# A fused attention and feed-forward layer: the residual input in pieces during attention, later maxima transposed between the first scores, and unread matmuls in four places

## The diff under test

The residual input is no longer loaded in one piece after the stores of a strip, but in four pieces, behind the last four of the seven chunks that are loaded during attention. The transposition of the later maxima moves between the two parts of the first quad's scores, and on ScalarE the negation moves ahead of the second exponential. A new function `keep_busy` issues f32 products of 128 columns whose result nobody reads: three after each of the first two quads of scores, and three ahead of each of two second-layer products of the feed-forward.

```diff
             load_x_chunk(i + 2, c)
+            if c >= NK - NQ:
+                load_residual(i, c - NK + NQ)
-    def load_residual(i):
-        sp.dma_start(x_res[0:C, :], x_queries[i, :, :]).then_inc(xres_loaded, 16)
+    def load_residual(i, f):
+        cols = slice(f * N, f * N + N)
+        sp.dma_start(x_res[0:C, cols], x_queries[i, :, cols]).then_inc(xres_loaded, 16)
...
-    load_residual(0)
     sp.wait_ge(ln_xc, NL)
...
         store(i)
-        load_residual(i + 1)
         load_valid(i + 2)
         stack_max(i + 1)
+    for f in range(NQ):
+        load_residual(STRIPS - 1, f)
     store(STRIPS - 1)
...
+    def keep_busy(bank, n):
+        for _ in range(n):
+            mm(ps[0:C, bank, 0:128], center[:, :], ident[:, :], start=True, stop=True)
...
         scores(i, q, 0)
-        scores(i, q, 1)
         if q == 0:
             pe.wait_ge(ln_xn, nth(i + 1, NL, NL))
             transpose_maxima(i, 1)
+        scores(i, q, 1)
+        if q < LAG:
+            keep_busy(O_BANK[0], 3)
...
         if 0 <= t - 3 < NQ - 1:
+            if t >= 4:
+                keep_busy(F_XC[0], 3)
             ffn_output(i, t - 3)
...
             banks = S_BANKS[part]
+            if q == 0 and part == 1:
+                maxima(i, 1)
             activation(...ACT.Exp).then_inc(exp_done, 1)
-        if q == 0:
-            maxima(i, 1)
...
-    dve.wait_ge(xres_loaded, 16 * nth(i, 1, 1))
+    dve.wait_ge(xres_loaded, 16 * nth(i, NQ, NQ))
```

## The program it belongs to

```
x = x + conv_attention(layernorm_channels(x))    # qkv, scores + rel. position, softmax, values, projection
t = to_tokens(x)
y = q_acc(einsum(q_mul(layernorm(t)), q_mul(W1)) ) + q_mul(b1)   # fp8e5 products, fp16 sums; hidden 384
t = t + qlinear(relu(y), W2, b2)
out = from_tokens(t)
```

## The kernel as it stood

| what | before |
|---|---|
| median of 3 runs (lowest, highest) | 6612.52 us (6602.06, 6618.13) |
| the profiled execution | 6596.54 us, span 6594.7 us |
| busy PE, DVE, ACT, POOL | 5486.0 (83%), 5117.1 (78%), 3705.1 (56%), 2127.7 us (32%) |
| mean granted TensorE clock | 0.919 |
| DMA from issue to landing: residual input (768 KB), one chunk of the strip (192 KB) | 5.8 us, 2.5 us |
| centre product of 512 columns in f32 (two records) | 1.02 us |

### One profiled run, no edit

One profiled execution on the slowest core, in us unless ns is written; L12 is line 12 of the kernel. 1 busy time (PEld: TensorE's weight loads), 2 busy tenths in 40 slices (PEclk: granted clock), 3 DMA queues, 4 the chain that ended last, 5 costly groups with the idle time before them and its releaser, 6 DMA issues.

```text
span 6594.7 us, 232861 instructions
## 1 busy us (share of the span) xinstructions
PE 5486.0 (83%) x92944; PEld 3607.1 (55%) x92944; DVE 5117.1 (78%) x8688; ACT 3705.1 (56%) x5618; POOL 2127.7 (32%) x1804
## 2 busy tenths in 40 slices
PE   4888888888888888888788887888887888888887
PEld 2655655655655555556455565555555555555555
DVE  4787787777787777777778778777787787777777
ACT  3555555555555555555555555555555555555555
POOL 0232342332332332332323323233233232332333
PEclk8989989989899989899899899999999999899998
DMA  3434434344344344344344443444434434344342
GB/s 75 76 73 86 75 76 85 73 80 80 74 83 77 76 82 77 74 83 77 70 76 76 80 76 75 81 73 82 77 75 81 76 73 84 70 82 77 75 81 51
DMA packets 358638, 506.64 MB, mean 77 GB/s; under 512 B 93864, under 2 KB 270585, under 8 KB 351650
## 3 DMA queue, kind: packets, MB, share of 16 engines
q1 hardware_dynamic: 357794, 492.95, 41.0%
HBM read 133.62 MB, written 50.33 MB: 28 GB/s over the span
## 4 chain that ended last, share of the span: by engine, by line
PE 57%; issue 15%; DVE 14%; ACT 7%; DMA 3%; SPq 1%; POOL 1%; DVEq 1%; ACTq 0%; POOLq 0%
PE ps L371 16%; PE ps L554 6%; DVE mx L1037 6%; PE ps L586 6%; PE ps L636 5%; PE ps L580 4%; PE ps L510 4%; PE ps L388 4%; DMA q_stack<-nm 3%; PE ps L656 3%; DVE arena L1016 2%; PE ps L395 2%; DVE r L1119 2%; PE ps L560 2%; PE ps L677 2%
## 5 line engine op out<-in xcount | busy, mean ns | idle before, releaser
L1059 DVE TENSOR_TENSOR arena<-arena 128x704 f16<-128x704 f32 (+1 forms) x1024 | 1113.9, 1126 | 371.3 <-ACT arena L875 365.4
L1193 POOL TENSOR_TENSOR arena<-arena 128x448 f16<-128x448 f32 (+1 forms) x1024 | 1232.7, 1226 | 420.4 <-ACT arena L875 417.5
L875 ACT ACTIVATE arena<-ps 128x1152 f32<-128x1152 f32 (+1 forms) x1024 | 944.3, 968 | 672.5 <-PE ps L554 638.4
L1203 POOL TENSOR_TENSOR z<-y,bq 96x512 f16<-96x512 f16 x256 | 285.2, 1114 | 3209.1 <-ACT y L926 3200.0
L1037 DVE TENSOR_REDUCE mx<-ps 128x3 f32<-128x432 f32 x2048 | 1113.0, 600 | 203.7 <-PE ps L510 196.4
L848 ACT CAST arena<-ps 96x512 f16<-96x512 f32 (+2 forms) x1216 | 726.4, 603 | 915.8 <-PE ps L371 883.3
L1016 DVE TENSOR_TENSOR arena<-ps,arena 96x512 f16<-96x512 f32 (+2 forms) x1216 | 787.8, 670 | 411.7 <-ACT arena L848 411.2
L554 PE MATMUL ps<-q_stack,k_stack 128*128 128x64 f16 x12288 | 579.5, 213 | 347.5 <-issue 212.4
L510 PEld LDWEIGHTS ps<-k_stack,q_stack 106*64 106x64 f16 x12288 | 421.2, 112 | 784.2 <-DVE mx L1037 540.1
L510 PE MATMUL ps<-k_stack,q_stack 106*64 106x144 f16 x12288 | 652.8, 237 | 178.6 <-DVE mx L1037 125.4
L586 PE MATMUL ps<-v_main,arena 128*64 128x33 f16 x24576 | 673.4, 189 | 92.3 <-issue 91.5
(11 more groups left out here) (131 smaller groups left out, 11498.1 us busy)
## 6 DMA issues: line engine op xcount, KB each, us to landing
q_stack<-arena SPq DMA_DIRECT2D x1920, 64.0 KB, 2.3
k_stack<-arena SPq DMA_DIRECT2D x1152, 99.0 KB, 4.2
x_in<-in_x_strips SPq DMA_DIRECT2D x390, 192.0 KB, 2.5
x_res<-in_x_queries SPq DMA_DIRECT2D x64, 768.0 KB, 5.8
y_strips<-y_sb SPq DMA_DIRECT2D x256, 192.0 KB, 2.2
q_stack<-arena SPq DMA_DIRECT2D x768, 48.0 KB
v_left<-v_tmp SPq DMA_DIRECT2D x512, 51.0 KB, 1.9
x_in<-in_x_strips SPq DMA_DIRECT2D x65, 36.0 KB, 1.7
```

What stands on the lines that cost most here:

```text
L875: activation(p32[q % NPS][:, cols].rearrange("p (b n) -> p b n", b=len(banks)), ps[:, banks[0]:banks[0] + len(banks), 0:H * 64], ACT.Exp). ...
L1059: tt(p_lo[q % NPS][:, cols], p32[q % NPS][:, cols], hi[:, cols], ALU.subtract).then_inc(plo_dve, 1)
L1193: tt(p_lo[q % NPS][:, cols], p32[q % NPS][:, cols], hi[:, cols], ALU.subtract)\
```

## On the chip

The kernel now needs 1.2% less time.

The changed kernel takes 6528.56 us as the median of 4 runs (6515.55 to 6539.93), against 6608.99 us before (4 runs, 6602.06 to 6618.13). The ratio is 0.9883 with a 95% interval of 0.9871 to 0.9896: 1.2% faster, about a third of the 3.4% that was forecast, and outside the stated range.

The account below looks back on a forecast made before the run. Late row maxima were taken to hold up the scores, with ScalarE's last LayerNorm cast the next limit. Saving 3.5 us in each of 63 strips (220 us) plus 10 us net from the fills gave 6385 us, range 6300 to 6490.

Parts of the forecast that it names:

- Step 1: Between strips: TensorE's 3.72 us idle before the scores is the maxima transfer waiting behind the residual input; 2.2 us go.
- Step 2: Whole kernel: the saving of 3.5 us, read from one strip's timeline, holds in each of 63 strips, 220 us.
- Step 3: Attention: the residual input loads there in four pieces, where the DMA engines are lightly used; no cost was counted.
- Step 4: Attention: the wait for the later maxima, about 2 us per strip, goes; VectorE can use about 1.3 us of it.
- Step 5: Attention and feed-forward: unread products cost little, three about 0.77 us; the clock returns about 0.5 us per strip; 10 us net.
- slow case: All twelve unread products on the path (3.1 us per strip, 195 us), maxima still late: near 6790 us; slower had 0.04.

## Afterwards

### Why the prediction was wrong

**The main cause of the measured 1.2%** is the unread matmuls, and not the loads or the order that came with them. Alone they made the kernel 1.7% faster (6475.5 us against 6591.2), and the change without them was 0.3% slower (ratio 1.0032). They act in two ways. Their instructions move TensorE's second loop over the strips, whose closing branch took 3.48 us in the mean before and takes 0.36 us after, 97 us in 31 strips; and their work keeps TensorE's clock up. With the products narrowed from 128 to 8 columns, at the same places of the code, the kernel had a ratio of 0.9955 to before instead of 0.9883, with the mean clock at 0.912 instead of 0.957. That the place of the code has an effect by itself was shown by moving the loop alone: 24 unread products, run once ahead of it in the kernel before, brought the branch to 0.90 us and the ratio to 0.993. In the traces, the long branch has a packet of the instruction queue starting within it in 30 of 31 rounds, and the short one in none. The steps, each as the ratio of two measured ratios, multiply to the whole:

| step | ratio | us |
|---|---|---|
| residual input in four pieces | 1.0109 | +72 |
| later maxima between the first scores | 0.9924 | -51 |
| unread products of 8 columns (place of the code, their own time) | 0.9923 | -51 |
| the same, 128 columns (the clock, their longer time) | 0.9928 | -48 |
| all | 0.9883 | -78 |

Each is uncertain by 0.2 to 0.3% either way, and they hold in this order. With the unread products already in place, the first two steps together cost 0.6% (0.9883 / 0.9827) instead of 0.3%.

**Step 1: the 3.7 us gap before the scores is a small transfer waiting behind the large residual one, and 2.2 us of it go in every strip.** Wrong, and this is the step that failed. The gap was the loop's closing branch, which waited for code: in the strip that was read the branch took 3.54 us against a gap of 3.72 us, and the maxima had landed 1.5 us before the scores began. With the residual moved away alone, the maxima did land earlier, 6.7 us ahead of the scores instead of 2.9, but the branch still took 3.4 us and the kernel became 72 us slower. Two things in the tables before could have warned. The waits put down to "issue" were 112 for 212.4 us, whose mean of 1.9 us does not fit 3.7 us in each of 63 strips. And "issue" means that no event the profile shows ended the wait, whereas a landing of maxima would have been named, as it was in the same table, in a line of its own with 123.8 us.

**Step 2: one strip stands for 63.** Wrong. The strip that was read is in the second loop. In the first loop the gap was 0.67 us in the mean, so there was nothing to save at this place; the stage ahead of the scores went from 18.02 to 17.33 us there and from 20.68 to 17.63 us in the second loop.

**Step 3: the pieces of the residual cost nothing, since the DMA engines are lightly used in attention.** Wrong: loaded in pieces with nothing else changed, they made the kernel 1.1% slower. Code is also loaded by DMA, in packets of 16 KB on the instruction queue, one about every 4 us in attention. The timeline of the changed kernel shows such a stall in the middle of a run of products without any wait in the program:

```profile
4192.51 0.29 PE L587 MATMUL ps<-v_left,arena 128*64 128x132 f16 x4
4192.64 0.24 PE L593 MATMUL ps<-v_main,arena 128*64 128x33 f16 x5
4194.56 0.34 PE L593 MATMUL ps<-v_main,arena 128*64 128x33 f16 x11 [1.68 <-issue]
```

Among the trace's DMA packets, one of the instruction queue ends at 4193.30, and the products go on 1.26 us later. Over all gaps of TensorE above 0.2 us that have no wait in the program, the middle half ends 1.3 to 1.5 us after such a packet, in all kernels that were run. With the residual in pieces alone these gaps grew from 2.1 to 2.4 us per strip in the first loop and from 2.5 to 3.1 us in the second, some 28 us in all. The Trainium skill, Runtime: NRT & Kernel Launch, section "Instruction fetch mechanics", says that the sequencer loads code in blocks of 16 KiB through its own DMA queue, and that a taken branch whose target is not at hand stalls for a fetch. The packets of 16 KB and the branch of 3.5 us with such a packet inside it agree with this; its remark that the fetch is otherwise hidden by the pace of issue does not hold in this attention stage, where the gaps come to 2 to 3 us per strip.

A second part is clock. Before, the projection ran at full clock in every strip. With the pieces alone, 14 strips had it at half clock for a part, and it took some 18 us longer in them than in as many others. One such stretch of the changed kernel (5 us windows: busy PE, PEld, DVE, ACT, POOL, granted clock, DMA share, GB/s), after gaps of 1.74 and 0.60 us in attention:

```profile
785.00:790.00 5.00, 4.14 (x137) 3.86 (x138) 4.46 (x8) 1.83 (x2) 2.91 (x3) 0.72 0.33 109
790.00:795.00 5.00, 5.00 (x110) 3.77 (x109) 3.94 (x8) 1.86 (x3) 3.00 (x3) 0.50 0.04 8
795.00:800.00 5.00, 5.00 (x111) 3.95 (x111) 2.51 (x6) 1.14 (x2) 0.00 (x0) 0.50 0.00 0
800.00:805.00 5.00, 5.00 (x34) 2.71 (x29) 2.42 (x5) 1.67 (x3) 0.00 (x0) 0.58 0.01 3
805.00:810.00 5.00, 4.93 (x28) 2.92 (x27) 4.80 (x8) 3.72 (x9) 0.00 (x0) 1.00 0.40 62
```

TensorE is busy throughout the three middle windows, at 1.2 GHz in two of them and in most of the third, and this strip's projection took 16.5 us instead of about 11.3. The two parts overlap, and at least 26 us of the 72 are not accounted for. That the pieces hold up the code packets is argued from the place and the growth of the gaps; it was not isolated, and the packets of the instruction queue took no longer themselves (1.06 us in the mean in attention, against 1.08 to 1.09 before). So the cause of this loss stays open.

**Step 4: the wait for the later maxima goes, worth 1.3 us per strip (82 us).** The wait went, from 123.8 to 7.5 us in the changed kernel, but the size was off: with the pieces in place, the new order alone was worth 0.8%, 51 us. These came in the second loop alone, 1.6 us per strip; the first loop lost its wait too and got no shorter. There the changed kernel has 60.8 us of "issue" in 29 waits at the transposition, ahead of the second part of the scores:

```profile
362.73 0.27 PE L520 MATMUL ps<-ident,mx 128*96 128x128 f32 x1 [2.06 <-issue]
```

The program waits there for the LayerNorm of the strip after, but that had ended 1.3 to 2.1 us earlier in each of these waits. Nearly all of them end 1.3 to 1.5 us after a packet of the instruction queue, and before the change the scores idled as long at the same place, 2.0 us in the mean of the first loop. So this is a wait for code too, and not a cost of the new order.

**Step 5: the unread products cost almost nothing and return about 0.5 us per strip by the clock.** Off on both sides. The row that was taken for the clock after a wait of the feed-forward (0.50) lies in attention, just after TensorE had waited 1.37 us for an exponential and 1.86 us for the maxima. In attention they delay real work. Three of them were put at 0.77 us, which is their time at full clock. In this timeline of the changed kernel they take 1.60 us at half clock, and the next quad's scores stand behind them:

```profile
3388.88 1.12 ACT L888 ACTIVATE arena<-ps 128x1152 f32<-128x1152 f32 x1
...
3390.52 1.60 PE L550 MATMUL ps<-ident,center 128*96 128x128 f32 x6
...
3391.91 1.49 PE L561 MATMUL ps<-q_stack,k_stack 128*128 128x64 f16 x24
```

The exponential that frees the banks of these scores ended at 3390.00, and they start at 3391.91; 1.4 of these 1.9 us are the unread products, and the rest is a gap ahead of those. Yet the wide products were worth 48 us net over the narrow ones, 0.75 us per strip. The effect on the place of the code was not thought of at all. The slow case was also added up wrongly: 195 us on 6612 us make about 6810 us, not 6790; nothing else rests on it.

**Why attention gained nothing.** The forecast had 3.5 us less per strip from it and the gap ahead of it. Gaps of TensorE without a wait in the program, those that end behind packets of the instruction queue, took its place: in the changed kernel 3.5 us of attention per strip in the first loop and 4.1 us in the second, against 1.9 and 1.6 us before. With the unread products alone they came to 4.5 us in the second loop, and to 3.1 us in the first, where no stall had gone. With the products 8 columns wide they were 2.0 and 2.8 us, so the growth in the first loop comes with the wide products, and with the higher clock. Part of what the branch stall released in the second loop came back as such waits; that the stall had been time in which code could arrive is argued from these numbers, not shown. The products alone still paid: in the second loop the strip's last stage got 3.0 us shorter for 0.6 us more attention.

### What to carry to other kernels

An idle time that ends by "issue" at a loop's first instruction is to be looked up as the loop's branch before any transfer is blamed: the view of the loop's source line gives its duration, and the landing times tell whether the transfer was still out. Take a gap from every strip, or at least from each copy of the loop, before multiplying it by the number of strips. Where an engine runs thousands of instructions per round, adding or removing some moves the code as well as the work, so a change of this kind needs a control that keeps the count and shrinks the work, and one that moves the code and adds no work.

### What was unexpected of the hardware

- The same loop body, written out twice, closed with a branch of 0.37 us at one place of the code and 3.5 us at the other, where a packet of the instruction queue came within the branch. 96 instructions run once ahead of the second copy brought it to a mean of 0.90 us.
- Twelve unread products of 128 columns, three in each of four places of a 100 us strip, gave a mean granted clock of 0.957, where products of 8 columns in the same places gave 0.912.
- A stage in which TensorE is issued about 1,350 products and weight loads in 23 us by the records of the window view waits for its own code: 1.3 to 4.5 us of attention per strip in these kernels.
